# Attention with softmax on one core: the P·V products move behind the second pair of transposes in TensorE's order

## The chip, the cores and the metric

The kernel runs on one core of a Trainium2 chip. The time is the device time of one launch in microseconds, the median of several runs of the same program. TensorE, VectorE, ScalarE, GpSimd and SyncE each run an instruction list of their own, written by hand here, and wait for each other by semaphores.

## The reference, cut to what matters

The whole network is two layers (softmax attention and a top-1 expert layer, then a gated delta rule and a top-2 expert layer). The change lies in the first attention:

```python
proj = jnp.einsum('bld,ed->ble', x, w_in)          # B=8, L=512, D=128
k_, v_, q_ = (proj[..., :d], proj[..., d:2 * d], proj[..., 2 * d:])
q, k, v = (heads(q_), heads(k_), heads(v_))        # 16 heads of 8
logits = jnp.einsum('bhld,bhmd->bhlm', q, k) * scale + bias[None]
attn = jax.nn.softmax(logits, axis=-1)
out = jnp.einsum('bhlm,bhmd->bhld', attn, v)
```

Each of the 8 x 16 heads has a 512 x 512 matrix of probabilities, which has to be turned (keys on the partitions) before it can be multiplied with v. That is 512 blocks of 128 x 512 in all. The expert layer's layernorm, routing and scatter of a finished batch run in the same stage.

## The kernel before, in words

The function `attention0` handles the heads in groups of four (`HG = 4`), and every group in four blocks of 128 queries. One block of one group is a round `R`; there are `NR = 128` rounds, 16 to a batch, and some more at the end for what lags behind. I write p for `R % 16`.

In a round four streams are at work, each at its own lag:

- **scores** (TensorE, L687 to L697): four products q·k, one per head, each from 8 rows of the array, into the four banks `pS`. Each waits until VectorE has read the same bank of the round before (`b_s`).
- **score** (VectorE, L466 to L479): adds the bias, writes `Pr` and takes the row's extreme. ScalarE's `expo` (L562) turns it into probabilities.
- **transposes** (TensorE, L702): block `m` is turned by four transposes into one of two banks `pT[m % 2]`. The blocks of a round are m, m+1, m+2, m+3 with `m = (R - 4) * 4`. A transposition waits until the block two before it has left its bank (`evacuated(m - 2)`).
- **evac** copies a bank into `PT[:, m % NPS]`, with `NPS = 6` slots: even blocks on VectorE (L481, semaphore `b_evd`), odd ones on ScalarE (L570, `b_eva`). A copy waits for the transposes (`b_pt`) and, since the slot is used again after six blocks, for the product that read it: `b_pv >= m - 5` (L484 and L485, L572 and L573).
- **values** (TensorE, L714): four products P·V of the round before, so of the blocks m-4 to m-1, into `pO`; each counts `b_pv` up by one.

In the list of one round VectorE has evac(m), score 0, score 1, evac(m+2), score 2, score 3 and then the odd jobs; ScalarE has evac(m+1), two exponentials, evac(m+3), two exponentials and its odd jobs. The odd jobs (`misc`, set by the table `MORDER`) are the projections of the next batch ("q", "k", "v"), the transposition of x ("t") and of h ("T"), the finished output of a group ("o", at p = 2, 6, 10, 14), the router ("r" at p = 1) and the ranking ("c" at p = 3, which TensorE does ahead of the scores and which has to wait for "o" on VectorE). At p = 9, 13, 1 and 5 ScalarE's `take` (L576) copies the finished `pO`, ahead of evac(m+1), and the first product of the next group waits for it (L720).

TensorE's list of a round is at L729 to L746: transposes m and m+1, "c" if any, the scores, the values, transposes m+2 and m+3, the odd job.

Of the kernel before, what the change touches and what calls it, by code (L numbers as in the profile page):

```python
# [14 lines left out]
LT = L // P  # L15
# [91 lines left out]
def attention0(nc, g, a, wr, LG, mx, slot):  # L107
# [10 lines left out]
    with Stage(nc, ["s_par", "s_c", "s_wl", "s_wm", "s_x0", "s_x1", "s_id", "s_silu", "s_cT", "s_cTs", "s_mc",  # L118
# [43 lines left out]
        NR = B * NG * LT  # L162
# [29 lines left out]
        for R in range(END):  # L192
# [16 lines left out]
            if p in O_AT and R >= 10 and (R - 10) // 4 < B * NG:  # L209
                MORDER.append((R, "o", (R - 10) // 4))  # L210
        USE = {(kind, x): u for u, (_, kind, x) in enumerate(MORDER)}
        at_round = lambda R: [(kind, x) for (rr, kind, x) in MORDER if rr == R and kind != "c"]
        first = lambda R: [(kind, x) for kind, x in at_round(R) if kind == "q" and 0 <= R < 3]
# [3 lines left out]
        with nc.Block() as block:  # L217
# [390 lines left out]
            def _(pe):  # L608
# [78 lines left out]
                def scores(R):  # L687
                    G, i = R // LT, R % LT
                    if i == 0:
                        pe.wait_ge(r["b_pm"], USE[("q", G)] + 1)  # L690
                        pe.wait_ge(r["b_pm"], USE[("k", G)] + 1)
                    for hh in range(HG):
                        if R:
                            pe.wait_ge(r["b_s"], (R - 1) * HG + hh + 1)
                        rows = slice(32 * hh, 32 * hh + HD0)
                        mm(pS[hh][:, :], qp[rows, G % SLOTS, i * P:(i + 1) * P], kp[rows, G % SLOTS, :],  # L696
                           start=True, stop=True, tile_position=(32 * hh, 0)).then_inc(r["b_qk"], 1)  # L697

                def evacuated(m):
                    pe.wait_ge(r["b_evd"] if m % 2 == 0 else r["b_eva"], m // 2 + 1)  # L700

                def transposes(m):  # L702
                    R, hh = m // HG, m % HG
                    G, j = R // LT, R % LT
                    if j == 0:
                        pe.wait_ge(r["b_exp"], G * HG * LT + (LT - 1) * HG + hh + 1)
                    if m >= 2:
                        evacuated(m - 2)
                    for t in range(LT):
                        last = TR(pT[m % 2][:, t * P:(t + 1) * P], Pr[:, (G % 2) * HG + hh, t, j * P:(j + 1) * P],  # L710
                                  ident[:, :])
                    last.then_inc(r["b_pt"], 1)

                def values(R):  # L714
                    G, j = R // LT, R % LT
                    b = G // NG
                    if j == 0:
                        pe.wait_ge(r["b_pm"], USE[("v", b)] + 1)
                        if G:
                            pe.wait_ge(r["b_oT"], G)  # L720
                    for hh in range(HG):
                        m = R * HG + hh
                        evacuated(m)
                        mm(pO[32 * hh:32 * hh + HD0 + 1, :], vp[:, b % 2, j, G % NG * HG + hh, :], PT[:, m % NPS, :],  # L724
                           start=(j == 0), stop=(j == LT - 1), tile_position=(0, 32 * hh)).then_inc(r["b_pv"], 1)
# [3 lines left out]
                for R in range(END):  # L729
                    m = (R - LT) * HG  # L730
                    for kind, x in first(R):
                        misc(kind, x)
                    if 0 <= m < NR * HG:
                        transposes(m)
                        transposes(m + 1)
                    if ranked_at(R) >= 0:
                        misc("c", ranked_at(R))
                    if R < NR:
                        scores(R)
                    if 0 <= R - LT - 1 < NR:  # L740
                        values(R - LT - 1)
                    if 0 <= m < NR * HG:
                        transposes(m + 2)
                        transposes(m + 3)
                    for kind, x in rest(R):
                        misc(kind, x)  # L746
        r.end(pool_dmas=True)
# [1939 lines left out]
```

## Time and profile before

| | |
|---|---|
| median of 3 runs | 2435.94 us (2431.95 to 2438.32) |
| the profiled execution | 2435.94 us, span 2434.2 us |
| TensorE busy over the span | 2024.5 us, 83% |
| VectorE | 1814.2 us, 75% |
| ScalarE | 1468.8 us, 60% |
| exponentials, L567 | 512 of 715 ns |
| score, L477 | 512 of 684 ns |
| evac on VectorE, L486 / on ScalarE, L574 | 256 of 688 ns / 256 of 586 ns |

The profile shows one execution. Busy times of TensorE overlap, since its products are pipelined, so how long a block of products holds the engine is read from the start of one block to the start of the next. A fp32 product appears as two records, a transposition as one. The rows further down are whole rows of the views; in the rows in order of time the columns are start, length, engine, line, operation, output and inputs, and in brackets the idle time of the engine ahead of it and who ended it.

### The profile page before, as it was taken

The page shows a single profiled execution, that of the slowest core. Times are in us where ns is not written, and L with a number is a line of the kernel's source. Part 1 is how long each engine was busy: PE and PEld are TensorE (multiplying, and loading weights), DVE is VectorE, ACT ScalarE, POOL GpSimd, SP SyncE. Part 2 cuts the span into 40 slices and gives each one's busy share as a digit, 9 for nine tenths or more (in the row PEclk, how much of TensorE's full clock was granted, in tenths as well). Part 3 has the DMA queues.
Part 4 walks back from the last instruction along what each step waited for, and adds up shares of the span by engine and source line. Part 5 has one row for each costly group of instructions (what it writes and reads, how often), then busy time and mean ns, then how long its engine had stood idle before and what let it go on. Part 6 is the DMA issues. An engine that isn't in the chain of part 4 may idle for free. (4 is left out here: it accounts for less than half of the span.)

```text
span 2434.2 us, 64356 instructions
## 1 busy us (share of the span) xinstructions
PE 2024.5 (83%) x25432; PEld 1282.6 (53%) x25432; DVE 1814.2 (75%) x4443; ACT 1468.8 (60%) x4032; POOL 786.5 (32%) x851
## 2 busy tenths in 40 slices
PE   6999999999985844799998898889989874869984
PEld 2555555555553622565565666656656553546552
DVE  6888888888872457998989999999899725653333
ACT  3777877787761243577777777777777571323221
POOL 0000010011003431344444444444444422006884
PEclk7999999999996976999999999999999885879997
DMA  6000000000005311000000000000000004335334
GB/s 243 1 5 6 6 10 5 7 9 6 9 5 141 91 43 31 11 14 13 12 14 14 14 14 14 13 4 13 13 14 5 4 5 126 92 86 114 45 44 91
DMA packets 110364, 85.57 MB, mean 35 GB/s; under 512 B 22430, under 2 KB 97858, under 8 KB 109936
## 3 DMA queue, kind: packets, MB, share of 16 engines
q1 hardware_dynamic: 96496, 68.31, 9.5%
q0 software_dynamic: 13568, 13.14, 3.3%
q8 instruction: 202, 3.31, 0.6%
q14 instruction: 98, 0.80, 0.1%
HBM read 59.22 MB, written 22.71 MB: 34 GB/s over the span
## 5 line engine op out<-in xcount | busy, mean ns | idle before, releaser
L567 ACT ACTIVATE Pr<-Pr,nmax 128x512 f32<-128x512 f32 x512 | 341.3, 715 | 130.8 <-DVE nmax L477 130.3
L477 DVE CUSTOM_DVE_ANT_0 Pr<-bank,Tb 128x512 f32<-128x512 f32 x512 | 331.1, 684 | 47.5 <-PE bank L696 44.9
L710 PEld LDWEIGHTS bank<-ident,Pr 128*128 128x128 f32 x2048 | 230.4, 145 | 176.7 <-issue 99.3
L710 PE MATMUL bank<-ident,Pr 128*128 128x128 f32 x2048 | 292.7, 285 | 11.3 <-DVE PT L486 7.9
L2474 PE MATMUL bank<-Wcv,hw 128*128 128x512 f32 x512 | 241.6, 616 | 5.3 <-ACT bank L2265 3.1
L2078 DVE TENSOR_TENSOR pr<-AC,Tc 128x30 f32<-128x30 f32 (+14 forms) x480 | 216.6, 451 | 33.6 <-POOL Tc L1952 19.8
L486 DVE COPY PT<-bank 128x512 f32<-128x512 f32 x256 | 176.2, 688 | 60.4 <-PE bank L710 59.0
L2079 DVE TENSOR_TENSOR Tc<-Tc,pr 128x30 f32<-128x30 f32 (+14 forms) x480 | 194.0, 404 | 16.5
L574 ACT ACTIVATE PT<-bank 128x512 f32<-128x512 f32 x256 | 150.1, 586 | 24.8 <-PE bank L710 23.6
L1901 POOL TENSOR_TENSOR Xs<-vt,Xs 128x512 f32<-128x512 f32 x64 | 80.9, 1279 | 246.1 <-DVE Xs L1994 245.7
L696 PE MATMUL bank<-kp,qp 8*128 8x512 f32 x1024 | 160.2, 667 | 0.0
L724 PE MATMUL bank<-PT,vp 128*9 128x512 f32 x1024 | 138.5, 610 | 19.8 <-issue 12.4
L2474 PEld LDWEIGHTS bank<-Wcv,hw 128*128 128x128 f32 x512 | 96.0, 195 | 108.3 <-issue 98.0
L266 POOL DMA_INDIRECT disp<-H,slot x32 | 31.8, 993 | 352.4 <-DVE slot L422 294.3
L2309 ACT ACTIVATE O<-O,nrm 128x64 f32<-128x64 f32 x512 | 125.3, 336 | 0.3 <-DVE nrm L2006 0.3
L2232 ACT ACTIVATE osq<-O 128x64 f32<-128x64 f32 x512 | 122.8, 248 | 0.1
L1929 POOL TENSOR_TENSOR O<-O,zs 128x512 f32<-128x512 f32 x64 | 84.2, 1322 | 112.7 <-ACT O L2309 112.7
L2497 PE MATMUL bank<-S,kq 64*32 64x128 f32 x4096 | 113.9, 283 | 4.2 <-DVE S L2094 4.2
L253 POOL TENSOR_SCALAR H<-X,rs,nm 128x128 f32<-128x128 f32 x32 | 13.9, 448 | 319.1 <-DVE nm L463 319.1
L2040 DVE SCALAR_TENSOR_TENSOR bank<-raw,cwq,bank 128x256 f32<-128x256 f32 x256 | 111.7, 482 | 4.6 <-ACT bank L2265 1.8
L1913 POOL TENSOR_TENSOR S<-S,GC 128x1024 f32<-128x1024 f32 x60 | 114.7, 1912 | 0.0
L1678 ACT ACTIVATE sg<-bank,biasT 128x512 f32<-128x512 f32 x64 | 44.0, 687 | 114.3 <-PE bank L1623 114.3
(407 smaller groups left out, 4427.4 us busy)
## 6 DMA issues: line engine op xcount, KB each, us to landing
aB<-alpha SPq DMA_DIRECT2D x64, 128.0 KB, 2.7
Tb<-scores SPq DMA_DIRECT2D x4, 1792.0 KB, 13.3
w<-in_L_ffn_W SPq DMA_DIRECT2D x16, 256.0 KB, 5.5
rawW<-in_L_ffn_up_w SPq DMA_DIRECT2D x16, 256.0 KB, 3.2
rawW<-in_L_ffn_gw SPq DMA_DIRECT2D x16, 256.0 KB, 3.5
rawW<-in_L_ffn_down_w SPq DMA_DIRECT2D x16, 256.0 KB, 4.1
disp<-Pr SPq DMA_DIRECT2D x1, 2580.0 KB
xin<-disp SPq DMA_DIRECT2D x8, 322.5 KB, 6.2
```

Source lines behind the costliest of these rows:

```text
L477: V.tensor_tensor_reduce(out=Pr[:, s, i, :], in0=pS[hh][:, :], in1=Tb[:, h, at:at + L], scale=-1.0, scalar=3.0e38, op0=ALU.add, op1=ALU.mi ...
L486: V.tensor_copy(PT[:, m % NPS, :], pT[m % 2][:, :]).then_inc(r["b_evd"], 1)
L567: A_(Pr[:, s, i, :], Pr[:, s, i, :], ACT.Exp, scale=-1.0, bias=nmax[:, s, i:i + 1])\
L574: A_(PT[:, m % NPS, :], pT[m % 2][:, :], ACT.Copy).then_inc(r["b_eva"], 1)
L696: mm(pS[hh][:, :], qp[rows, G % SLOTS, i * P:(i + 1) * P], kp[rows, G % SLOTS, :], start=True, stop=True, tile_position=(32 * hh, 0)).then ...
L710: last = TR(pT[m % 2][:, t * P:(t + 1) * P], Pr[:, (G % 2) * HG + hh, t, j * P:(j + 1) * P], ident[:, :])
L724: mm(pO[32 * hh:32 * hh + HD0 + 1, :], vp[:, b % 2, j, G % NG * HG + hh, :], PT[:, m % NPS, :], start=(j == 0), stop=(j == LT - 1), tile_p ...
L2078: link(V.tensor_tensor(o, bcast(AC[:, i + 1:CK, i], 2, i), bcast(Tc[:, i, 0:i], 1, n), ALU.mult))
L2079: link(V.tensor_tensor(Tc[:, i + 1:CK, 0:i], Tc[:, i + 1:CK, 0:i], o, ALU.add))
L2232: last = A_(osq[:, of], O[:, k % 2, f, of], ACT.Square, accum_out=nrm[:, k % 2, at:at + 1])
L2309: last = A_(of, of, ACT.Copy, scale=nrm[:, k % 2, HF * f + h:HF * f + h + 1])
L2474: last = mm(o[:, :], tokens(k, i), Wcv[:, i, 512 * f:512 * f + 512], start=(i == 0), stop=(i == KS - 1))
```

## The change

In the loop over the rounds the call of `values` moves from between the scores and the second pair of transposes to behind that pair. Nothing else is changed.

```diff
                     if R < NR:
                         scores(R)
-                    if 0 <= R - LT - 1 < NR:
-                        values(R - LT - 1)
                     if 0 <= m < NR * HG:
                         transposes(m + 2)
                         transposes(m + 3)
+                    if 0 <= R - LT - 1 < NR:
+                        values(R - LT - 1)
                     for kind, x in rest(R):
                         misc(kind, x)
```

First place: TensorE in a round with p = 2 (L696 are the scores, L724 the values, L710 the transposes, L684 the odd job "o"; `b_evd` and `b_eva` are the counts of finished copies on VectorE and ScalarE). Before:

```order
L696 MATMUL bank<-kp,qp 128x512 [waits b_s] x4
L724 MATMUL bank<-PT,vp 9x512 [waits b_evd]
L724 MATMUL bank<-PT,vp 9x512 [waits b_eva]
L724 MATMUL bank<-PT,vp 9x512 [waits b_evd]
L724 MATMUL bank<-PT,vp 9x512 [waits b_eva]
L710 MATMUL bank<-ident,Pr 128x128 [waits b_evd]
L710 MATMUL bank<-ident,Pr 128x128 x3
L710 MATMUL bank<-ident,Pr 128x128 [waits b_eva]
L710 MATMUL bank<-ident,Pr 128x128 x3
L684 MATMUL bank<-ident,oT 128x128 [waits b_oT,b_pm]
```

The same place now:

```order
L696 MATMUL bank<-kp,qp 128x512 [waits b_s] x4
L710 MATMUL bank<-ident,Pr 128x128 [waits b_evd]
L710 MATMUL bank<-ident,Pr 128x128 x3
L710 MATMUL bank<-ident,Pr 128x128 [waits b_eva]
L710 MATMUL bank<-ident,Pr 128x128 x3
L724 MATMUL bank<-PT,vp 9x512 [waits b_evd]
L724 MATMUL bank<-PT,vp 9x512 [waits b_eva]
L724 MATMUL bank<-PT,vp 9x512 [waits b_evd]
L724 MATMUL bank<-PT,vp 9x512 [waits b_eva]
L684 MATMUL bank<-ident,oT 128x128 [waits b_oT,b_pm]
```

The eight transposes of blocks m+2 and m+3, with their two waits for the copies of m and m+1, now stand directly behind the scores, and the four products behind them.

Second place: VectorE in a round without an odd job ahead (L486 is evac, L477 the score, which shows as two instructions). This list is the same in both kernels:

```order
L486 COPY PT<-bank 128x512 [waits b_pv,b_pt]
L477 ISA Pr,nmax<-bank,Tb 128x512 [waits b_pt,b_qk]
L477 ISA nmax 128x1
L477 ISA Pr,nmax<-bank,Tb 128x512 [waits b_pt,b_qk]
L477 ISA nmax 128x1
L486 COPY PT<-bank 128x512 [waits b_pv,b_pt]
L477 ISA Pr,nmax<-bank,Tb 128x512 [waits b_pt,b_qk]
L477 ISA nmax 128x1
L477 ISA Pr,nmax<-bank,Tb 128x512 [waits b_pt,b_qk]
L477 ISA nmax 128x1
```

Each copy waits for two counts, `b_pt` of the transposes and `b_pv` of the values. No wait has been changed by the move.

## Rows read from the trace of the kernel before

**Rows 1.** Busy time by stretch, 120 to 600 us: busy us per engine, clock, DMA share, GB/s.

```profile
120.00:600.00 480.00, 449.51 (x3206) 244.63 (x3205) 408.37 (x1176) 374.58 (x614) 41.19 (x55) 0.97 0.02 7
```

**Rows 2.** Instructions by line, 120 to 600 us: busy us, mean ns, idle before, releaser.

```profile
L486 DVE COPY PT<-bank 128x512 f32<-128x512 f32 x180 | 123.8, 688 | 39.7 <-PE bank L710 38.7
L724 PE MATMUL bank<-PT,vp 128*9 128x512 f32 x720 | 97.1, 611 | 16.8 <-issue 10.1 <-ACT hT L556 3.3 <-ACT qp L551 3.2
```

**Rows 3.** In order of time: a round with p = 12, to the next round's scores.

```profile
441.80 1.14 PE L696 MATMUL bank<-kp,qp 8*128 8x512 f32 x8
...
442.87 1.05 PE L724 MATMUL bank<-PT,vp 128*9 128x512 f32 x8
...
443.57 0.69 DVE L477 CUSTOM_DVE_ANT_0 Pr<-bank,Tb 128x512 f32<-128x512 f32 x1
...
443.85 1.09 PE L710 MATMUL bank<-ident,Pr 128*128 128x128 f32 x8
...
444.54 0.69 DVE L486 COPY PT<-bank 128x512 f32<-128x512 f32 x1 [0.27 <-PE bank L710]
...
444.77 1.02 PE L655 MATMUL bank<-hT,wk 128*128 128x512 f32 x2
...
445.63 1.04 PE L710 MATMUL bank<-ident,Pr 128*128 128x128 f32 x8
...
446.36 0.08 DVE L477 DVE_READ_ACCUMULATOR2_ANT nmax<- 128x1 f32 x1
...
446.60 1.14 PE L696 MATMUL bank<-kp,qp 8*128 8x512 f32 x8
```

**Rows 4.** In order of time: a round with p = 11, behind an "o".

```profile
436.62 1.32 PE L696 MATMUL bank<-kp,qp 8*128 8x512 f32 x8
...
437.94 0.69 DVE L486 COPY PT<-bank 128x512 f32<-128x512 f32 x1
...
439.77 0.69 DVE L486 COPY PT<-bank 128x512 f32<-128x512 f32 x1
```

**Rows 5.** In order of time: a round with p = 5.

```profile
405.09 1.14 PE L696 MATMUL bank<-kp,qp 8*128 8x512 f32 x8
...
406.56 0.59 ACT L574 ACTIVATE PT<-bank 128x512 f32<-128x512 f32 x1
```

**Rows 6.** In order of time: a round with p = 8.

```profile
420.18 1.14 PE L696 MATMUL bank<-kp,qp 8*128 8x512 f32 x8
...
421.37 0.69 DVE L486 COPY PT<-bank 128x512 f32<-128x512 f32 x1
```

**Rows 7.** In order of time: a round with p = 2, to the next scores.

```profile
300.79 1.14 PE L696 MATMUL bank<-kp,qp 8*128 8x512 f32 x8
...
302.35 0.69 DVE L486 COPY PT<-bank 128x512 f32<-128x512 f32 x1
...
304.18 0.69 DVE L486 COPY PT<-bank 128x512 f32<-128x512 f32 x1
...
308.20 1.14 PE L696 MATMUL bank<-kp,qp 8*128 8x512 f32 x8
```

**Rows 8.** In order of time: a round with p = 9, to the next scores.

```profile
254.56 1.14 PE L696 MATMUL bank<-kp,qp 8*128 8x512 f32 x8
...
257.16 0.59 ACT L574 ACTIVATE PT<-bank 128x512 f32<-128x512 f32 x1
...
261.52 1.14 PE L696 MATMUL bank<-kp,qp 8*128 8x512 f32 x8
```

**Rows 9.** In order of time: scores with p = 9 and p = 10, one batch later.

```profile
337.85 1.14 PE L696 MATMUL bank<-kp,qp 8*128 8x512 f32 x8
...
346.01 1.14 PE L696 MATMUL bank<-kp,qp 8*128 8x512 f32 x8
```

**Rows 10.** Busy time by stretch: the round of rows 8, and that of rows 9.

```profile
254.50:261.50 7.00, 5.17 (x42) 3.06 (x40) 4.98 (x14) 6.94 (x12) 0.00 (x0) 1.00 0.00 1
337.80:346.00 8.20, 6.54 (x42) 4.56 (x40) 5.16 (x13) 7.63 (x12) 0.00 (x0) 0.79 0.00 0
```

## The prediction, made before the run

> **What bounds the kernel now.** I read the busy time by stretch first. In 480 us of the attention stage TensorE is busy for 449.5 us, 94%, VectorE for 85% and ScalarE for 78%, and the granted clock is 0.97 of full [rows 1]. The reader is to see that two engines are near their limit at once, so that neither has much slack to hide a wait in. Next come the groups by line. VectorE's copy of a turned block has 39.7 us of idle time ahead of it, nearly all of it ended by the transposes, and the values have 16.8 us ahead of them [rows 2]. So the move aims at something real: VectorE waits for transposes that stand behind the values. What decides is the order of time within one round, so I read that last.
>
> A plain round [rows 3]: scores start at 441.80, values at 442.87 (1.07 later), the second transposes at 443.85 (0.98 later), the odd job at 444.77 (0.92), the next first transposes at 445.63 (0.86), the next scores at 446.60 (0.97). The sum is 4.80, and in this round TensorE does not wait at all. VectorE starts the copy of m+2 at 444.54, which is 0.69 behind the start of the transposes, after an idle 0.27; its last score ends at 446.44, 1.90 behind the start of the copy, and the next scores need that. So two loops run beside each other: TensorE's own work, 4.80, and the loop scores, values, transposes, copy, two scores, next scores, which is 0.98 + 0.69 + 1.90 + 0.16 + 1.07 = 4.80 as well.
>
> **The change part by part.** It adds and removes no instruction. It moves four products (1.0 us of TensorE) in each round behind eight transposes. I measure everything from the moment at which the scores give TensorE free, 1.07 after their start, and call it zero.
>
> 1. *The transposes come earlier.* Those of m+2 can start at 0 and not at 0.98. They need the copy of m off VectorE, those of m+3 (0.44 later) the copy of m+1 off ScalarE. Before, the values covered 0.98 us of any delay of these copies. That cover is gone: call w what a copy now makes the transposes wait.
>
> 2. *The values come later*, at w + 0.98. From a block of transposes to whatever follows the rows show 0.92 and 0.97 [rows 3]; to values they never show it. These products use the array in parts, as the scores do, so I take 0.98 (these rows are the nearest) and 0.92 to 1.15 as bounds: the upper one leaves 0.17 for a change of the array's shape, which now comes twice more in a round.
>
> 3. *The copy of m+2 now waits for the values.* By the kernel's line 484 it needs the product of block m-4, since it goes into that block's slot of six. This is the first of the values of this very round. Before, they stood ahead of the transposes, and the wait never counted. Now the four products run side by side and end together, 1.05 after their start [rows 3], plus 0.04 for the semaphore. So the copy starts at w + 0.98 + 1.09 = w + 2.07. Before it was at 0.98 + 0.69 = 1.67 or, in a late round, when VectorE got to it. On VectorE the scores 2 and 3, the odd jobs and the next copy of m are queued behind it, and TensorE's next scores wait for them.
>
> 4. *The round.* Last score ends 1.90 behind the start of the copy, the next scores' last product follows 0.07 later, and after 1.07 TensorE is free: a round takes w + 2.07 + 3.04 = w + 5.11. TensorE's own 4.80 to 4.9 is now shorter in every round, so the loop over VectorE sets the time alone.
>
> 5. *How large w is.* VectorE's odd jobs stand between the last score and the copy of m. In the p = 11 round behind an "o" the scores start at 436.62 and, their last product being late by 0.18, free TensorE at 437.87; the copy of m runs from 437.94 to 438.63 [rows 4]. With 0.04 for the semaphore w = 0.80. Before, this cost VectorE a little and TensorE nothing, since the copy of m+2 started at 439.77, 1.90 behind the zero and bound by VectorE. Now it will be at 2.87.
>    The other late rounds by the same reading. p = 8: zero at 421.25, copy ends 422.06 [rows 6], and the loop before gave it 0.1 of slack that goes: w = 0.92. p = 5 and p = 1: zero at 406.16, ScalarE's copy of m+1 ends at 407.15 [rows 5], with the same 0.1 at 1.09, and the transposes that need it are the second four: w = 0.69. p = 2: zero at 301.86, copy ends 303.04 [rows 7], w = 1.31; besides, this round's next scores start at 308.20, with the copy of m+2 at 304.18, so 4.02 and not 1.97 behind that copy, because "c" waits for VectorE's "o": 2.08 more. p = 9: zero at 255.63, ScalarE's copy of m+1 ends at 257.75 [rows 8] behind a table load; before, the values waited for it as well. By w = 1.8 the round would take 6.9; ScalarE's own queue, which sets it already (261.52 - 254.56 = 6.96), makes it 7.05.
>    In the eight other rounds (p = 0, 3, 4, 6, 10, 12, 13, 14) the copies end at most 0.2 to 0.8 late against their transposes; from the rounds I put 1.45 for the eight together.
>
> 6. *The sum of a batch of 16 rounds.* Three rounds behind "o" (p = 7, 11, 15) of 5.91: 17.7. p = 8: 6.0. p = 1 and 5: 11.6. p = 2: 5.11 + 1.31 + 2.08 = 8.5. p = 9: 7.05. Eight others: 42.3. Together 93.2 us. Before, a batch at full clock took 337.85 - 254.56 = 83.3 us [rows 8, 9]. So +9.9 us a batch. Values run in the 123 rounds 5 to 127 beside scores, 7.7 batches: +76 us. The profiled execution is the median, 2435.94 us, so the sum stands against the median itself: 2512.
>
> 7. *The clock.* The p = 9 round takes 6.96 at a granted clock of 1.00 and 346.01 - 337.85 = 8.16 at a mean of 0.79 [rows 8 to 10], so a drop of TensorE to its lower level (1.2 GHz of 2.4) costs 1.2 there. At 0.97 over 480 us [rows 1] about 6% of the time is at the lower level. The drops stand behind TensorE's longest waits, and the new loop makes more waits. I add 2 us for one or two more drops: **2514 us**.
>
> **The rivals.**
>
> *The loop shift alone* (8%). The copy of m+2 is late by 2.07 - 1.67 = 0.40 in each round, 0.3 where TensorE's 4.80 bound it before, but the late rounds hide their w, if VectorE's idle time absorbs it. 123 x 0.34 = 42: 2478. For it: VectorE is idle 15% of the stage. Against: that idle time lies in front of the copy of m+2, so behind w and not ahead of it.
>
> *The clock falls for long* (12%). TensorE now stops once or twice in each round. The drop of rows 9 and 10 came behind a wait of 1.7. If a drop follows each of the waits of 0.7 and more, eight a batch, it costs up to 8 x 1.2 x 7.7 = 74 more, half of it 37: about 2551. Against: the same wait of 1.7 left the clock at 1.00 in the round of rows 8.
> The Trainium skill ("TensorE: Matmul & The Clock Gate", "A second HAM failure mode: psum-queue depth-cycling") tells of a kernel in which TensorE pauses so often between groups of products, cycling through PSUM banks, that the clock swings between its levels and throughput suffers. By that rule the changed kernel would go with this rival; by rows 8 and 10, where a longer wait than most of the new ones left the clock full, it would not.
>
> *Nothing happens* (4%). TensorE is 94% busy and its work is the same, so the order inside a round would be immaterial: 2436. Against: step 3 needs no load, only the count.
>
> *Faster* (4%). If the copy of m+2 did not wait for the values (its slot free by then), it would start at VectorE's own pace, some 1.3 instead of 1.67; TensorE's 4.80 would bound the plain rounds, those behind the scores of "o" rounds would win 0.23, and the waits for ScalarE at p = 1, 5 and 9 (0.6, 0.6 and 0.9) would be covered by transposes. That is 3.3 a batch, 25 us: 2411. For it: it is what the 39.7 us of idle time ahead of the copy suggest. It decides by whether the first product of this round has the slot; with six slots and a lag of four blocks at m, six at m+2, it has.
>
> **How the numbers follow.** Forecast 72%, the rivals 8, 12, 4 and 4. Step 2's bounds, -0.06 to +0.17 in 123 rounds, are -7 and +21, and the 1.45 of step 5 may be off by half, 6 us: the forecast's own range is 2500 to 2537. Up to 2542 it takes in some of the clock's case, down to 2484 a lateness that VectorE partly absorbs. About 0.3%, 7 us, is what a measurement can tell from no change. Faster by more 4%, within it 4%, slower 92%.
>
> **What would show it.** The batch between two scores with p = 9 grows from 83.3 to about 93. In a plain round the copy of m+2 starts 3.1 behind the scores' start, its idle time on VectorE is put down to values (L724) and no longer to transposes, and rises from 0.27 to about 0.7. The transposes behind the scores show a wait for the copy on VectorE, 0.8 at p = 7, 11 and 15, which the second transposes did not have before. Behind the stage nothing changes. I am wrong if the copy starts before the values end, if the late rounds are no longer than the plain ones, or if the clock falls well below 0.95 in the stage.

## The result, and the profile after

The changed kernel takes 2535.72 us (median of 4, 2534.53 to 2539.79) against 2437.13 us before: ratio 1.042, 95% interval 1.039 to 1.045, so 98.6 us slower. In a later set it was 2539.67 us, ratio 1.043 (1.041 to 1.046). The forecast was 2514, its range 2484 to 2542. The profiled execution of the changed kernel took 2550.71 us (span 2548.9), 15 us above the median. Where the size of the whole stage matters, a profiled execution of the later set stands beside it (2533.38 us, span 2531.6), which is nearer the median.

From the page of the changed kernel, two of the costliest groups:

```profile
L710 PE MATMUL bank<-ident,Pr 128*128 128x128 f32 x2048 | 301.4, 289 | 82.4 <-DVE PT L486 62.2
...
L486 DVE COPY PT<-bank 128x512 f32<-128x512 f32 x256 | 176.5, 689 | 178.7 <-PE bank L724 175.8
```

And the same copy on the page of the kernel before:

```profile
L486 DVE COPY PT<-bank 128x512 f32<-128x512 f32 x256 | 176.2, 688 | 60.4 <-PE bank L710 59.0
```

The number of instructions on each engine is the same as before. What the reader is to see is in the last column: the idle time ahead of VectorE's copy is 178.7 us where it was 60.4 over the whole run, and it is ended by the values (L724) and no longer by the transposes. The transposes themselves now wait 82.4 us, 62.2 of them for VectorE's copies.

The plain round of [rows 3] has its answer here, p = 12 and the next scores, in order of time:

```profile
498.11 1.25 PE L696 MATMUL bank<-kp,qp 8*128 8x512 f32 x8
...
499.30 1.40 PE L710 MATMUL bank<-ident,Pr 128*128 128x128 f32 x8
499.33 0.59 ACT L574 ACTIVATE PT<-bank 128x512 f32<-128x512 f32 x1
...
500.62 1.04 PE L724 MATMUL bank<-PT,vp 128*9 128x512 f32 x8
...
501.76 0.69 DVE L486 COPY PT<-bank 128x512 f32<-128x512 f32 x1 [1.17 <-PE bank L724]
...
503.53 1.31 PE L696 MATMUL bank<-kp,qp 8*128 8x512 f32 x8
```

From scores to scores it takes 5.42 us where it took 4.80. VectorE stands idle for 1.17 us and starts its copy 1.14 behind the start of the values. Here ScalarE's copy of m+1, ending at 499.92, is late too: the eight transposes stretch over 1.40 and the values start 0.3 later for it. So the copy starts 3.65 behind the scores' start where the prediction's signs named 3.1, and the idle time is 1.17 and not 0.7. Of the 0.5 in the first, ScalarE's late copy is 0.3, 0.1 is that the scores free TensorE 1.19 behind their start and not 1.07, and the rest is in steps 2 and 3 (below).

The late round of [rows 4], p = 11:

```profile
492.05 1.32 PE L696 MATMUL bank<-kp,qp 8*128 8x512 f32 x8
...
493.38 0.69 DVE L486 COPY PT<-bank 128x512 f32<-128x512 f32 x1
494.13 1.09 PE L710 MATMUL bank<-ident,Pr 128*128 128x128 f32 x8 [0.76 <-DVE PT L486]
495.15 1.04 PE L724 MATMUL bank<-PT,vp 128*9 128x512 f32 x8
496.28 0.69 DVE L486 COPY PT<-bank 128x512 f32<-128x512 f32 x1 [0.99 <-PE bank L724]
```

The scores free TensorE at 493.30 or so, it stands 0.76 for the copy of m, the values start 1.02 behind the transposes and the copy of m+2 1.13 behind the values, at 2.98 where it was 1.90 before. The round is 6.06 from scores to scores (498.11 - 492.05), against 5.18 before.

A batch in the changed kernel, between the scores of two rounds with p = 9, at a granted clock of 1.00:

```profile
384.58 1.31 PE L696 MATMUL bank<-kp,qp 8*128 8x512 f32 x8
...
479.52 1.31 PE L696 MATMUL bank<-kp,qp 8*128 8x512 f32 x8
```

That is 94.9 us, against 83.3 in [rows 8, 9]. What the clock takes in the other batches stands under step 7.

### The profile page after: what moved, and what is told of

Same layout as the page of the kernel before. It is cut to its first block and busy times, and to the rows that moved or that the text cites. A ratio compares the mean times of both kernels' runs of the same rounds, so it can differ in the third digit from the quotient of the medians.

```text
span 2548.9 us, 64356 instructions
## 1 busy us (share of the span) xinstructions
PE 2078.4 (82%) x25432; PEld 1291.6 (51%) x25432; DVE 1824.3 (72%) x4443; ACT 1476.3 (58%) x4032; POOL 784.9 (31%) x851
## 5 line engine op out<-in xcount | busy, mean ns | idle before, releaser
L710 PE MATMUL bank<-ident,Pr 128*128 128x128 f32 x2048 | 301.4, 289 | 82.4 <-DVE PT L486 62.2
L710 PEld LDWEIGHTS bank<-ident,Pr 128*128 128x128 f32 x2048 | 231.3, 147 | 254.7 <-DVE PT L486 162.3
L477 DVE CUSTOM_DVE_ANT_0 Pr<-bank,Tb 128x512 f32<-128x512 f32 x512 | 331.0, 684 | 37.8 <-PE bank L696 37.8
L486 DVE COPY PT<-bank 128x512 f32<-128x512 f32 x256 | 176.5, 689 | 178.7 <-PE bank L724 175.8
L2474 PE MATMUL bank<-Wcv,hw 128*128 128x512 f32 x512 | 246.8, 627 | 6.2 <-ACT bank L2265 3.9
L2078 DVE TENSOR_TENSOR pr<-AC,Tc 128x30 f32<-128x30 f32 (+14 forms) x480 | 206.8, 431 | 33.4 <-POOL Tc L1952 19.6
L2079 DVE TENSOR_TENSOR Tc<-Tc,pr 128x30 f32<-128x30 f32 (+14 forms) x480 | 205.3, 428 | 16.5
L696 PE MATMUL bank<-kp,qp 8*128 8x512 f32 x1024 | 170.2, 666 | 0.0
L724 PE MATMUL bank<-PT,vp 128*9 128x512 f32 x1024 | 147.8, 649 | 0.0
L1929 POOL TENSOR_TENSOR O<-O,zs 128x512 f32<-128x512 f32 x64 | 84.4, 1323 | 110.8 <-ACT O L2309 110.8
L1580 POOL DMA_INDIRECT acc<-eo,ids x64 | 101.0, 1577 | 39.8 <-issue 18.6
```

The lines of the kernel that those rows point to most:

```text
L477: V.tensor_tensor_reduce(out=Pr[:, s, i, :], in0=pS[hh][:, :], in1=Tb[:, h, at:at + L], scale=-1.0, scalar=3.0e38, op0=ALU.add, op1=ALU.mi ...
L486: V.tensor_copy(PT[:, m % NPS, :], pT[m % 2][:, :]).then_inc(r["b_evd"], 1)
L2078: link(V.tensor_tensor(o, bcast(AC[:, i + 1:CK, i], 2, i), bcast(Tc[:, i, 0:i], 1, n), ALU.mult))
L2079: link(V.tensor_tensor(Tc[:, i + 1:CK, 0:i], Tc[:, i + 1:CK, 0:i], o, ALU.add))
L2474: last = mm(o[:, :], tokens(k, i), Wcv[:, i, 512 * f:512 * f + 512], start=(i == 0), stop=(i == KS - 1))
```

## The experiments

The theory to test: the move costs in two ways. The copy of m+2 waits for the values, since its slot is freed by them (the slot wait), and copies that are late are no longer covered by the values (w). The rivals: one of the two alone, or a price of the array's changes of shape, or of the clock. All ratios are to the kernel before, run on the same chips in the same set.

### Seven slots for the turned blocks

```diff
-        NPS = 6
+        NPS = 7
```

> The changed order with seven slots for the turned blocks. VectorE's copy of m+2 then needs products of the round before only, which are long done; ScalarE's copy of m+3 still needs the first product of this round. Theory (the slot wait is what the move cost, and lateness of the copies comes on top of it): the loop over VectorE falls back under TensorE's own 4.9 per round, the late copies find slack again and are late by less. A batch between scores with p = 9 takes about 85, against 95 in the changed kernel and 83.3 before; time 2452, between 2440 and 2465; the idle time ahead of the copy on VectorE that is ended by the values is gone. Rival 1 (the slot only shifts each round by 0.4, the rest is the lost cover of late copies, which stays): 16 x 0.4 = 6.4 per batch less, 2487. Rival 2 (the array's changes of shape cost it): 2535 as it is.

Measured: 2432.07 us, ratio 0.998 (0.996 to 1.000). The groups by line of 120 to 600 us:

```profile
L710 PE MATMUL bank<-ident,Pr 128*128 128x128 f32 x1456 | 202.4, 280 | 22.5 <-DVE PT L486 15.1 <-ACT PT L574 6.6
...
L486 DVE COPY PT<-bank 128x512 f32<-128x512 f32 x182 | 125.1, 687 | 12.7 <-PE bank L710 11.5 <-DVE X L445 0.2
```

VectorE's wait for the values is gone and its wait for transposes is a third of that in [rows 2]. A batch between the scores of two rounds with p = 9, as busy time by stretch, where the 1.00 is the granted clock:

```profile
340.25:424.25 84.00, 78.87 (x575) 41.97 (x574) 72.69 (x211) 66.29 (x110) 8.23 (x11) 1.00 0.02 7
```

And a late round with p = 11:

```profile
435.07 1.14 PE L696 MATMUL bank<-kp,qp 8*128 8x512 f32 x8
...
436.76 1.09 PE L710 MATMUL bank<-ident,Pr 128*128 128x128 f32 x8 [0.55 <-DVE PT L486]
437.78 1.05 PE L724 MATMUL bank<-PT,vp 128*9 128x512 f32 x8
437.84 0.69 DVE L486 COPY PT<-bank 128x512 f32<-128x512 f32 x1
...
440.69 1.14 PE L696 MATMUL bank<-kp,qp 8*128 8x512 f32 x8
```

A batch takes 84.0 us, one less than expected. Of the 11.6 us that a batch had lost, 10.9 are gone with one slot more. The copy of m+2 starts at 437.84, beside the start of the values and not 1.13 behind it. TensorE still waits 0.55 in this late round, which takes 5.62 where it took 5.18 before (441.80 - 436.62, [rows 3, 4]), so w has not gone; other rounds of the order are shorter than before (p = 9 takes 6.29 and not 6.96), since the transposes cover part of TensorE's wait for `take`, and the two nearly balance: 84.0 against 83.3 at the same clock. Rival 1 (2487), by which the lost cover would stay whole, is out, and rival 2 too, since the array changes its shape as often here as in the changed kernel. The time is 20 us under what I expected, against a batch that is 1 us under it (8 us). The other 12 are mostly the clock, for which the expectation had no term. In the kernel before, three batches of seven take 87.3 and not 83.3 us, at a granted clock of 0.94 (step 7, below): 12 us. With seven slots the batches behind the first are 85.1, 84.3, 84.0, 84.0, 84.4 and 81.3, which is some 2 us for the clock. So in time the loss is gone, but a part of that is the clock: at full clock the order is still 0.7 us a batch behind.

### The control: seven slots, the order before

> Control: the order before with seven slots. All theories: the slot wait never ended last in this order, so 2437 within 7 us.

Measured: 2438.64 us, ratio 1.000 (0.998 to 1.002). The slot wait cost nothing in the order before. The same edit is worth 4.2% in the one order and nothing in the other.

### The values between the two groups of four transposes

```diff
                     if 0 <= m < NR * HG:
                         transposes(m + 2)
+                    if 0 <= R - LT - 1 < NR:
+                        values(R - LT - 1)
+                    if 0 <= m < NR * HG:
                         transposes(m + 3)
-                    if 0 <= R - LT - 1 < NR:
-                        values(R - LT - 1)
```

> Six slots, the values between the transposes of m+2 and those of m+3. Theory: the products are done 0.58 + 1.14 = 1.72 behind the end of the scores (plus w, the lateness of the copy of m), near the 1.67 at which the copy of m+2 started before, and the values cover ScalarE's copy of m+1 again but not VectorE's of m. A batch of about 87, so 2464, between 2450 and 2480; the rounds behind an 'o' (p = 7, 11, 15) stay the longest, at about 5.6. Rival (the lateness alone is the cost, no matter where the slot is freed): above 2500. Rival (only the slot counts): 2440.

Measured: 2464.38 us, ratio 1.011 (1.006 to 1.015). The late round, p = 11, in order of time:

```profile
453.46 1.31 PE L696 MATMUL bank<-kp,qp 8*128 8x512 f32 x8
...
455.52 0.66 PE L710 MATMUL bank<-ident,Pr 128*128 128x128 f32 x4 [0.75 <-DVE PT L486]
...
456.10 1.05 PE L724 MATMUL bank<-PT,vp 128*9 128x512 f32 x8
...
457.24 0.69 DVE L486 COPY PT<-bank 128x512 f32<-128x512 f32 x1 [0.56 <-PE bank L724]
...
459.40 1.14 PE L696 MATMUL bank<-kp,qp 8*128 8x512 f32 x8
```

The values start 0.58 behind the transposes, and the copy 1.14 behind the values: 1.72, as worked out. For a round in which no copy is late this is nearly the 1.67 of before. What remains as the price of this order are the late rounds, which keep their w of 0.8: 5.94 from scores (453.46) to scores (459.40) here, where I had expected about 5.6. Both rivals are out, above 2500 for the lateness alone and 2440 for the slot alone.

### VectorE's odd jobs behind the next copy

```diff
                     if 0 <= m < NR * HG:
                         evac(m)
+                    jobs(R - 1)
                     if R < NR:
                         score(R * HG)
```

`jobs` holds what stood at the end of a round: the normalised x, the odd jobs, the statistics of the finished batch.

> The changed order, six slots; VectorE does the odd jobs of a round behind the first copy of the next round and not ahead of it. Theory: the copy of m is then in time for the transposes of m+2, so the lateness w goes where VectorE's odd jobs made it: 0.8 at p = 7, 11, 15, 1.0 at p = 8, 0.6 at p = 2, some tenths in five more, together 4.9 per batch; the wait for the values stays. Time 2498, between 2485 and 2510, p = 7 rounds at 5.2 and not 6.0. Rival (all of the cost is the slot wait, lateness costs nothing of its own): within 7 us of the changed kernel's 2536. Rival (the scores, now behind the odd jobs, become late): slower than 2536.

Measured: 2496.39 us, ratio 1.025 (1.020 to 1.029). The round behind an "o", p = 11 (the scores are L702, the transposes L716, the values L730 in this kernel):

```profile
379.74 1.31 PE L702 MATMUL bank<-kp,qp 8*128 8x512 f32 x8
...
379.79 0.69 DVE L486 COPY PT<-bank 128x512 f32<-128x512 f32 x1
...
380.98 1.09 PE L716 MATMUL bank<-ident,Pr 128*128 128x128 f32 x8
...
382.00 1.04 PE L730 MATMUL bank<-PT,vp 128*9 128x512 f32 x8
...
383.14 0.69 DVE L486 COPY PT<-bank 128x512 f32<-128x512 f32 x1 [0.17 <-PE bank L730]
```

The transposes do not wait, and the copy of m+2 is 3.40 behind the scores' start instead of 4.23. With six slots the lateness that VectorE's odd jobs make is worth 39 us, where the expectation, from w as in step 5, had 4.9 a batch, 38 us. Together with the first experiment: the two costs are not a plain sum. Taking this lateness away gives 39 us, taking the slot wait away gives all of the loss.

### The odd jobs late, with seven slots

> The changed order, seven slots, VectorE's odd jobs behind the first copy of the next round. Theory (with the slot wait gone, what is left of the changed order's cost is w, 0.62 at p = 7, 11 and 15, which TensorE waits for itself since its own work is the longest loop now): 1.9 us a batch less than with seven slots alone, so 2418 against 2432, between 2410 and 2426, and rounds p = 7, 11, 15 at about 5.0 and not 5.6. Rival (TensorE's wait is only moved to the scores, which now come behind the odd jobs): 2432 within 7.

Measured: 2437.68 us, ratio 1.0005 (0.998 to 1.003). A miss in the time, which is the rival's, though not for the rival's reason: the rounds with p = 7, 11 and 15 do take 5.0 and not 5.6. But the round with p = 9 grows from 6.3 to 6.85, in order of time with ScalarE's table loads:

```profile
344.65 1.14 PE L702 MATMUL bank<-kp,qp 8*128 8x512 f32 x8
...
345.26 1.28 ACT L566 ACT_TABLE_LOAD   x1
...
347.75 1.28 ACT L573 ACT_TABLE_LOAD   x1
...
351.50 1.14 PE L702 MATMUL bank<-kp,qp 8*128 8x512 f32 x8
```

The square root behind the first table load needs VectorE's statistics, which are an odd job and now come behind the next round's first copy. The ranking at p = 3 waits for "o", which is put off behind a copy too: the scores of p = 2 to those of p = 4 are 14.0 us apart where seven slots alone had 11.5, part of that with the clock at its lower level. Two waits of half a microsecond and more have taken the place of three.

### Two places in the queues, in the order after and in the order before

```diff
-                    if R >= 9 and (R - 9) % 4 == 0 and (R - 9) // 4 < B * NG:
-                        take((R - 9) // 4)
                     if 0 <= m < NR * HG:
                         evac(m + 1)
+                    if R >= 9 and (R - 9) % 4 == 0 and (R - 9) // 4 < B * NG:
+                        take((R - 9) // 4)
...
-                    if p == 2 and b + 1 < B:
-                        normed(b + 1)
                     for kind, x in at_round(R):
                         misc(kind, x)
+                    if p == 2 and b + 1 < B:
+                        normed(b + 1)
```

> The changed order, seven slots, and two places changed in the queues: ScalarE's take of a finished output behind its copy of m+1, and VectorE's 'o' ahead of the normalised x at p = 2. Theory: at p = 1 and p = 9 the transposes of m+3 wait for that copy (0.88 and 1.44 behind the scores' end); it comes 0.5 earlier, and take is hidden by eight transposes. The ranking at p = 3 waits for 'o', which comes 1.1 earlier. Together 2 us a batch: 2415, between 2405 and 2425. Rival (take's wait comes back at the values): 0.5 less of gain at each, 2422.

> The same two edits in the queues on the order before, six slots. Here the values stand directly behind the scores, so take behind the copy makes them wait 0.5 longer at p = 1, 5, 9 and 13, 2 us a batch; 'o' earlier gives back 1.1 and perhaps a drop of the clock behind that wait. Theory: 2437 to 2445, no gain. Rival (the edits help in any order): 2420.

Measured: with the changed order and seven slots 2421.9 us, ratio 0.996 (0.994 to 0.998); with the order and the slots before 2452.29 us, ratio 1.008 (1.005 to 1.011). The sign of the second is as expected, its size is not: it was slower than my 2437 to 2445. The first lies at its rival's 2422, and its interval overlaps that of seven slots alone (0.996 to 1.000), so that it gained anything is not shown by the times. Two batches of it, between rounds with p = 9, as busy time by stretch:

```profile
256.78:341.19 84.41, 80.13 (x574) 42.51 (x574) 72.56 (x211) 66.42 (x110) 8.21 (x11) 0.98 0.03 8
341.19:424.18 82.99, 78.51 (x575) 41.90 (x574) 72.46 (x211) 66.43 (x110) 8.22 (x11) 1.00 0.02 7
```

At full clock a batch is 83.0 us and not 84.0, half of the 2 us expected: p = 1 takes 5.02 and not 5.51, and p = 9 stays at 6.3. Every second batch gives the gain back to the clock. In the order before, p = 1, 5 and 13 are 0.5 longer each, as expected. What I had left out is p = 9: the values wait 2.1 there (1.7 before), and the clock falls behind it. It takes 7.06 once, at a granted clock of 1.00, and 8.5 or 9.9 in the five batches behind that. One of these:

```profile
349.63:358.15 8.52, 6.37 (x41) 3.71 (x40) 4.70 (x12) 7.29 (x12) 0.00 (x0) 0.80 0.00 0
```

### All of it, and a choice of it

> All of it: changed order, seven slots, both edits in the queues, VectorE's odd jobs behind the next copy. Theory: the gains add, 3.9 us a batch against seven slots alone, 2402, between 2392 and 2415, faster than both kernels. Rival (VectorE's 4.6 a round becomes the bound, or the ranking's wait comes back since 'o' now stands behind a copy): 2415.

Measured: 2425.52 us, ratio 0.995 (0.993 to 0.997), outside the range and 10 us above the rival too. The gains do not add: p = 9 is at 6.85 again, and the ranking's wait that the rival named is back, p = 2 taking 6.9 where the two queue edits alone had 5.8. So the last kernel puts off only the three "o" that nothing waits for:

```diff
+                put_off = lambda R: [u for u in at_round(R) if u[0] == "o" and R % 16 in (6, 10, 14) and R < NR]
...
                     if 0 <= m < NR * HG:
                         evac(m)
+                    for kind, x in put_off(R - 1):
+                        misc(kind, x)
```

> The changed order, seven slots, both edits in the queues, and of VectorE's odd jobs only the 'o' of p = 6, 10 and 14 behind the next copy; those of p = 1, 2, 7, 8 and the rest stay where they were, so that nothing at p = 9 and p = 3, where all of them put off made longer waits, changes. Theory: rounds p = 7, 11, 15 at 5.0 and not 5.62, p = 9 still 6.3, a batch of 81.1 against 83.0 with both queue edits alone: ratio to the kernel before 0.990, near 2410, faster than both kernels. Rival (TensorE at its lower clock takes the gain back, as it did in part when all odd jobs were put off): ratio 0.996.

Measured: 2414.4 us, ratio 0.991 (0.989 to 0.994), faster than both kernels by more than the interval. The starts of its rounds with p = 9, 10, 11 and 12 (the scores are L700):

```profile
333.68 1.14 PE L700 MATMUL bank<-kp,qp 8*128 8x512 f32 x8
...
339.98 1.14 PE L700 MATMUL bank<-kp,qp 8*128 8x512 f32 x8
...
344.51 1.14 PE L700 MATMUL bank<-kp,qp 8*128 8x512 f32 x8
...
349.50 1.14 PE L700 MATMUL bank<-kp,qp 8*128 8x512 f32 x8
```

These are p = 9 at 6.30, p = 10 at 4.53 and p = 11 at 4.99, where the kernel before has 6.96, 4.50 and 5.17. So a kernel with the changed order can be the faster one. That the order itself is better is not shown: with the slot alone the two orders tie (0.998 and 1.000), and putting off the three "o" was not tried in the order before.

> The changed kernel itself once more, for the number beside the others: ratio 1.0418 to the kernel before.

Measured: ratio 1.043 (1.041 to 1.046), as said.

## Why the prediction was right, and where its terms were off

**What bounds the kernel** held: two loops of equal length in the plain round, and the move left TensorE's work as it was and lengthened the loop over VectorE. The slot wait and the lost cover are both seen, in the rows and by the experiments. The time is 22 us above the forecast, and these terms make the difference.

**Step 1 and 5, the lost cover.** The waits are those of the list: 0.76 plus the semaphore at p = 11 (0.80 forecast). At p = 2 the trace of the changed kernel has

```profile
439.25 1.09 PE L710 MATMUL bank<-ident,Pr 128*128 128x128 f32 x8 [1.27 <-DVE PT L486]
...
441.41 0.69 DVE L486 COPY PT<-bank 128x512 f32<-128x512 f32 x1 [0.99 <-PE bank L724]
...
445.44 1.14 PE L696 MATMUL bank<-kp,qp 8*128 8x512 f32 x8
```

1.31 forecast, 1.27 plus the semaphore measured, and the next scores 4.03 behind the copy (4.02). What failed in step 5 is the term for the eight other rounds. I had put 1.45 for them together; by the starts of their values it is 1.9, since ScalarE's copy of m+1 is late in four of them, p = 4, 12, 13 and 14 (0.3 in the plain round above), which I had nearly left out.

**Step 2.** From the transposes to the values it is 1.02 (494.13 to 495.15), within the bounds and 0.04 over the value taken.

**Step 3.** From the start of the values to the copy it is 1.13 or 1.14, not 1.09. I had taken the end of the records plus a semaphore from the transposes. These two small terms are 0.09 in a round and at most 1.4 us in a batch. As they recur in every round, they are the larger part of what a batch is off by, 1.7 us; the eight rounds of step 5 are some 0.5 of it.

**Step 6, the sum of a batch**, was mis-sized for it: 93.2 forecast, 94.9 measured, so +11.6 and not +9.9. In seven batches that is 82 and not 69 us. The other 0.7 batch, the rounds 5 to 8 and 121 to 127, gave less than its share, some 3 us.

Step 6 also counts only the rounds that have scores. The blocks that lag behind are still turned and multiplied behind the last scores, and there the new order waits as well. It is a term put at nothing without a reason. From the last scores to the odd job behind the last values, in the kernel before and in the changed one (later set):

```profile
709.78 1.31 PE L696 MATMUL bank<-kp,qp 8*128 8x512 f32 x8
...
731.48 0.63 PE L684 MATMUL bank<-ident,oT 128*128 128x128 f32 x4 [0.78 <-ACT oT L580]
```

```profile
800.34 1.31 PE L696 MATMUL bank<-kp,qp 8*128 8x512 f32 x8
...
830.47 0.63 PE L684 MATMUL bank<-ident,oT 128*128 128x128 f32 x4 [0.81 <-ACT oT L580]
```

That is 21.7 and 30.1 us, so 8.4 more (6.8 in the execution of 2550.71 us), some of it at the lower clock.

**Step 7, the clock**, was mis-sized too. The granted clock in the stage, changed kernel and with seven slots (it is 0.97 before, [rows 1]):

```profile
84.00:813.00 729.00, 644.14 (x4255) 333.45 (x4257) 537.23 (x1538) 502.46 (x812) 53.57 (x72) 0.95 0.02 6
```

```profile
84.00:704.00 620.00, 584.43 (x4220) 308.64 (x4212) 531.86 (x1527) 488.08 (x804) 53.66 (x72) 0.99 0.02 7
```

What this costs is read from whole batches. Two neighbouring batches before, then three neighbouring ones in the changed kernel, each between rounds with p = 9:

```profile
254.56:337.85 83.29, 77.89 (x575) 42.21 (x574) 72.73 (x211) 66.36 (x111) 8.20 (x11) 1.00 0.03 8
337.85:425.16 87.31, 82.17 (x575) 45.23 (x574) 72.92 (x211) 66.63 (x111) 8.21 (x11) 0.94 0.02 7
```

```profile
286.26:384.58 98.32, 87.48 (x575) 45.34 (x574) 72.81 (x211) 67.46 (x110) 8.21 (x11) 0.95 0.02 7
384.58:479.52 94.94, 83.27 (x575) 43.28 (x574) 72.71 (x211) 67.44 (x110) 8.21 (x11) 1.00 0.02 6
479.52:578.44 98.92, 87.81 (x574) 45.34 (x573) 72.71 (x211) 67.45 (x110) 8.21 (x11) 0.95 0.02 6
```

The second column is the length. Before, three batches of the seven between rounds 9 and 121 have drops and are 4.0 us longer. In the changed kernel it is five of seven, 3.4 to 5.6 us longer, and in the execution of the later set all seven, 0.8 to 4.2 us longer. Step 7 had priced a drop at the 1.2 us of the p = 9 round. The same slow batch before has a second one at p = 3, where the round takes 7.58 and not 4.67:

```profile
392.71:400.29 7.58, 7.58 (x40) 4.21 (x37) 4.76 (x17) 3.06 (x5) 0.00 (x0) 0.55 0.00 1
```

That is 2.9 us.

**The terms put together**, for the execution of the later set, whose span is 97.4 us longer than before. Its seven batches take 676.4 us against 589.3: 87.1 more, of which 11.65 x 7 = 81.5 are the loop at full clock and 5.5 are more drops (9 in the execution of 2550.71 us), where step 7 allowed 2. The other rounds with scores are 3.4 longer, the end of the stage 8.4, and the rest of the kernel 1.5 shorter. I did no run that holds the clock and changes the loop, so the clock's share is an estimate: it takes each batch at full clock as 11.65 us longer, as in the two that can be compared (11.65 here, 11.8 for the first).

**The rivals.** "Nothing happens" is out by the 4.2%. "The loop shift alone" fell with the late rounds, and for the reason given against it. "Faster" named its own condition, a free slot, and the seventh slot met it: 0.998 and not the 0.99 of its 2411, since at p = 7, 11 and 15 TensorE now waits 0.55 itself and at p = 1 and 9 the transposes of m+3 wait for the same copy that the values waited for (0.3 and 0.85). "The clock falls for long" came in small part: it was priced at 37 us, and 5 to 9 are measured. The batch of 94.9 us holds all the waits of 0.7 and more and went without a drop, but it is one of few that did.
The Trainium skill ("TensorE: Matmul & The Clock Gate", "A second HAM failure mode: psum-queue depth-cycling") lets the clock swing when TensorE pauses often between groups. The trace agrees in direction: the granted clock goes from 0.97 to 0.95, and five batches of seven have a drop where three had one. In size it is 5 to 9 us and not 37.

## What to carry to other kernels

When a block of work is moved behind another in an in-order engine, list not only what waits for the block that comes earlier but who needs a buffer that the block now coming later gives back; a wait that never ended last before is still in the code, and it becomes the loop. Before calling an order worse, give it one buffer more: here 2 KB per partition made the order 4.2% better, and as good as the other. And edits in the queues depend on the order: the same two cost 0.8% in the one, and in the other they cost nothing. So they are to be tried together. Last, take whole batches at full clock and batches with a drop apart before explaining a difference of a few us.

## What the hardware showed that was not expected

Four products that share the array by columns end 1.05 us behind their start by their records, but the engine that waits for the first of them started 1.13 to 1.14 behind it, 0.09 later, where a copy that waits for a transposition starts 0.04 behind the record's end. Behind a block of eight transposes, such a group of products starts 1.02 after the block's start where an ordinary product starts after 0.92 [rows 3]. And the share of time at TensorE's lower level moved both ways with the order of the same work: 0.97 before, 0.95 and 0.96 after, 0.99 with seven slots. A drop costs what the round it falls in cannot hide: 1.2 us at p = 9, 2.9 at p = 3.
